# Eight-core scan and expert-retrieval kernel: first-group start regrouped (unread products, rotation rates on GpSimd, third group's statistics split)

### What is the reference?

```python
x = x + attn(layernorm(x))     # x: 8 sequences of 512 tokens, 128 wide
x = x + ffn(layernorm(x))

def attn(x):                   # a complex first-order recurrence, 64 frequencies
    decay = sigmoid(x @ W_decay + b_decay)
    a = decay * (cos(0.1 * freqs) + 1j * sin(0.1 * freqs))
    u = (x @ W_spec)[..., :nf] + 1j * (x @ W_spec)[..., nf:]
    h[t] = a[t] * h[t - 1] + u[t]          # over the 512 tokens of a sequence
    return concat(h.real, h.imag) @ W_out

def ffn(x):                    # product keys: top 8 of 32 on two axes, 8 heads
    q = batchnorm(x @ w_q)                 # over ALL 4096 tokens
    scores, indices = top8(top8(q1 @ keys1) + top8(q2 @ keys2))
    return sum(softmax(scores) * gelu(x . down_embed[indices]) * up_embed[indices])
```

### Which lines change?

The unread products before the first real one go from 10 to 7, and those between the centring and the first spectrum from 2 to 1. The rates are made on GpSimd, in four operations ahead of the fine phases, where VectorE made them in three; VectorE's coarse phases wait for the third of them. On VectorE the third group's `bn_stats` stay ahead of the first scan, while their aggregation and the epsilon (`first_variances`) move behind the first `gsin`. The third group's root moves on GpSimd from ahead of the first `gcos` to behind the second group's sine part.

```diff
@@ semaphores @@
         pool_consts, positions, table_step, tables = sem("pool_consts"), sem("positions"), sem("table_step"), sem("tables")
         ident_done, centre_done, centre_mm, wc_done = sem("ident_done"), sem("centre_done"), sem("centre_mm"), sem("wc_done")
         sines_done, cosines_done = sem("sines_done"), sem("cosines_done")
-        fine_done, sign_done, table_mm, table_done = sem("fine_done"), sem("sign_done"), sem("table_mm"), sem("table_done")
+        rate_done, fine_done, sign_done, table_mm, table_done = sem("rate_done"), sem("fine_done"), sem("sign_done"), sem("table_mm"), sem("table_done")
         first_ready, stats, ready, last_ready, rooted = sem("first_ready"), sem("stats"), sem("ready"), sem("last_ready"), sem("rooted")
         spec_mm, scaled_act, scaled_dve, dec_mm, decay_done = sem("spec_mm"), sem("scaled_act"), sem("scaled_dve"), sem("dec_mm"), sem("decay_done")
         rotated, turned, pin_done, pin_mm = sem("rotated"), sem("turned"), sem("pin_done"), sem("pin_mm")
@@ -262,11 +262,11 @@
 
         LAST, HALF = GROUPS - 1, TILES // 2
         PAIR_ENDS = 7, 14, 18, NP
-        RATE_STEPS, TABLE_STEPS = 3, 9
+        TABLE_STEPS = 6
         FIRST = 3
-        WARM = 10
+        WARM = 7
         BRIDGE = 4
-        GAPS = 2, 6
+        GAPS = 1, 6
         ACT_FIRST = 3
         WIDE_N = 48
         EARLY = 3
@@ -847,9 +847,17 @@
                     pool.wait_ge(ready, k - FIRST + 1)
                     inverse_roots(k, 0 if k < GROUPS else TILES, 2 * TILES if k >= TILES else TILES)
 
+                pool.wait_ge(small_in, 16)
+                pool.tensor_scalar(rates[:, 1, :], freq, 0.1, 1.0 / (2.0 * math.pi), ALU.mult, ALU.mult).then_inc(rate_done, 1)
+                pool.wait_ge(rate_done, 1)
+                pool.tensor_scalar(rates[:, 0, :], rates[:, 1, :], COARSE, None, ALU.add).then_inc(rate_done, 1)
+                pool.wait_ge(rate_done, 2)
+                pool.tensor_scalar(rates[:, 2, :], rates[:, 0, :], COARSE, None, ALU.subtract).then_inc(rate_done, 1)
+                pool.wait_ge(rate_done, 3)
+                pool.tensor_tensor(rates[:, 3, :], rates[:, 1, :], rates[:, 2, :], ALU.subtract).then_inc(rate_done, 1)
                 pool.wait_ge(pool_consts, 1)
-                pool.wait_ge(table_step, RATE_STEPS)
                 pool.wait_ge(positions, 2)
+                pool.wait_ge(rate_done, 4)
                 pool.tensor_tensor(ph[:, 3, :, :], pos[:, :, :], rates[:, 3, :].unsqueeze(1).to_broadcast([P, TILES, F]), ALU.mult).then_inc(fine_done, 1)
                 first_roots(0)
                 for g in range(GROUPS):
@@ -860,6 +868,8 @@
                     pool.tensor_tensor(sin_part[:, g % 2, :, 1, :], scaled[:, g % 2, :, 0:F], sines[:, :, :], ALU.mult).then_inc(turned, 1)
                     if g == 0:
                         first_roots(1)
+                    if g == 1:
+                        first_roots(2)
                     if 0 < g < LAST:
                         pool.wait_ge(rotated, g + 1)
                         pool.wait_ge(turned, g + 1)
@@ -869,7 +879,6 @@
                     if g == 0:
                         pool.wait_ge(out_w_in, 16)
                         pool.tensor_scalar(woutsw[0:F, :], woutsw[0:F, :], -1.0, None, ALU.mult).then_inc(sign_done, 1)
-                        first_roots(2)
                         pool.wait_ge(table_done, 1)
                     else:
                         roots(g + 2)
@@ -974,16 +983,10 @@
                     steps[0] += 1
                     dve.wait_ge(table_step, steps[0])
 
-                def rotation_rates():
-
-                    dve.wait_ge(small_in, 16)
-                    then(dve.tensor_scalar(rates[:, 1, :], freq, 0.1, 1.0 / (2.0 * math.pi), ALU.mult, ALU.mult))
-                    then(dve.tensor_scalar(rates[:, 2, :], rates[:, 1, :], COARSE, COARSE, ALU.add, ALU.subtract))
-                    then(dve.tensor_tensor(rates[:, 3, :], rates[:, 1, :], rates[:, 2, :], ALU.subtract))
-
                 def coarse_phases():
 
                     dve.wait_ge(positions, 2)
+                    dve.wait_ge(rate_done, 3)
                     then(dve.tensor_tensor(ph[:, 0, :, :], pos[:, :, :], rates[:, 2, :].unsqueeze(1).to_broadcast([P, TILES, F]), ALU.mult))
                     then(dve.tensor_scalar(ph[:, 1, :, :], ph[:, 0, :, :], ROUND, ROUND, ALU.add, ALU.subtract))
                     then(dve.tensor_tensor(ph[:, 2, :, :], ph[:, 0, :, :], ph[:, 1, :, :], ALU.subtract))
@@ -1026,7 +1029,6 @@
                         dve.wait_ge(x1_done, g + 1)
                     return statistics(st2, g, half * HALF, (half + 1) * HALF)
 
-                rotation_rates()
                 first_variances(0)
                 coarse_phases()
                 fine_phases()
@@ -1066,7 +1068,7 @@
                         dve.tensor_tensor(pin[:, g % 2, :], cos_part[:, g % 2, :, :, :].rearrange("p c r f -> p (c r f)"),
                                           sin_part[:, g % 2, :, :, :].rearrange("p c r f -> p (c r f)"), ALU.add).then_inc(pin_done, 1)
                     if g == 0:
-                        first_variances(2)
+                        counted1 = statistics1(2)
                     elif g < LAST:
                         aggregated(g + FIRST - 1)
                     if 0 < g and g + FIRST < GROUPS:
@@ -1089,6 +1091,7 @@
                     after(dve, out_mm, g - 1)
                     dve.tensor_tensor(gsin[:, g % 2, :], state[:, g % 2, :], sine_p, ALU.mult).then_inc(gsin_done, 1)
                     if g == 0:
+                        first_variances(2, counted1)
                         counted1 = statistics1(FIRST)
                     elif g < LAST:
                         counted2 = statistics2(g - 1, 1)
```

### What does the profiler show before the change?

One profiled execution on the slowest core, in us unless ns is written; L12 is line 12 of the kernel. 1 busy time (PEld: TensorE's weight loads), 2 busy tenths in 40 slices (PEclk: granted clock), 3 DMA queues, 4 the chain that ended last, 5 costly groups with the idle time before them and its releaser, 6 DMA issues.

```text
span 133.8 us, 3255 instructions; the slowest of 8 cores (132.7 to 133.8 us)
## 1 busy us (share of the span) xinstructions
PE 107.2 (80%) x1070; PEld 89.9 (67%) x1070; DVE 113.9 (85%) x643; ACT 77.4 (58%) x176; POOL 68.1 (51%) x119
## 2 busy tenths in 40 slices
PE   5999997979999999999999996070003997879891
PEld 5988886778988989678988442050003996747890
DVE  1879899999997898973874999999999999999830
ACT  4069524586885967876165353809991114999501
POOL 4416786999899896873290875551006231200000
PEclk9999999999999999999999999965555589999999
DMA  4499899970000000000000000000000000000011
GB/s 128 134 261 294 287 339 329 321 264 7 5 2 0 0 0 7 0 0 0 0 5 0 2 0 0 2 0 0 2 0 0 7 5 0 0 0 5 5 39 39
DMA packets 3472, 8.34 MB, mean 62 GB/s; under 512 B 512, under 2 KB 1024, under 8 KB 3072
## 3 DMA queue, kind: packets, MB, share of 16 engines
q1 hardware_dynamic: 3312, 8.11, 19.2%
q10 hardware_dynamic: 144, 0.03, 0.1%
HBM read 7.88 MB, written 0.26 MB: 61 GB/s over the span
## 4 chain that ended last, share of the span: by engine, by line
PE 50%; DVE 30%; ACT 12%; POOL 3%; issue 2%; POOLq 0%; DVEq 0%; ACTq 0%
PE pair_bank L322 7%; DVE bidx L1185 6%; PE pair_bank L559 5%; PE low_bank L383 5%; PE out_bank L370 4%; PE low_bank L394 3%; DVE X L1250 3%; ACT distance L774 3%; PE out_bank L371 3%; ACT X L779 3%; PE out_bank L582 3%; DVE posu L1200 3%; PE mid_bank L559 3%; DVE best L1178 3%; DVE st L1000 3%; DVE eprod L1219 2%
## 5 line engine op out<-in xcount | busy, mean ns | idle before, releaser
L559 PE MATMUL pair_bank<-Yw,X 128*128 128x48 f16 (+2 forms) x256 | 8.7, 198 | 12.0 <-DVE X L1250 12.0
L559 PEld LDWEIGHTS pair_bank<-Yw,X 128*128 128x128 f16 x256 | 8.5, 106 | 12.4 <-DVE X L1250 12.3
L322 PE MATMUL pair_bank<-wc,xT_sb 128*128 128x256 f32 x64 | 16.4, 381 | 0.0
L834 POOL TENSOR_TENSOR rs<-ve,half_pow 128x4 f32<-128x4 f32 (+2 forms) x12 | 14.5, 1207 | 3.4 <-ACT ve L625 1.9
L636 ACT ACTIVATE scaled<-pair_bank,rs 128x256 f32<-128x256 f32 x31 | 12.6, 473 | 6.0 <-PE pair_bank L322 5.2
L1000 DVE BATCH_NORM_STATS2 st<-x_sb 128x6 f32<-128x128 f32 x60 | 13.5, 278 | 0.2
L370 PE MATMUL out_bank<-out_w_sb,gcos 128*128 128x128 f32 x60 | 12.2, 285 | 1.8 <-POOL gcos L885 1.8
L646 ACT ACTIVATE xn<-x_sb,sh,rs 128x128 f32<-128x128 f32 x30 | 12.3, 486 | 2.3 <-POOL sh L838 2.3
L885 POOL TENSOR_TENSOR gcos<-state,table 128x256 f32<-128x256 f32 x16 | 11.4, 729 | 2.5 <-DVE state L1083 1.8
L322 PEld LDWEIGHTS pair_bank<-wc,xT_sb 128*128 128x128 f32 x64 | 11.0, 190 | 1.1 <-ACT wc L667 0.2
L370 PEld LDWEIGHTS out_bank<-out_w_sb,gcos 128*128 128x128 f32 x60 | 9.1, 191 | 3.8 <-POOL gcos L885 3.6
(11 more groups left out here) (229 smaller groups left out, 288.9 us busy)
## 6 DMA issues: line engine op xcount, KB each, us to landing
x_sb<-x SPq DMA_DIRECT2D x8, 256.0 KB, 8.1
xT_sb<-xT SPq DMA_DIRECT2D x8, 256.0 KB, 9.1
key_sb<-key_w SPq DMA_DIRECT2D x1, 1296.0 KB, 14.0
wq_sb<-query_w SPq DMA_DIRECT2D x1, 1024.0 KB, 16.1
expert_sb<-expert_w SPq DMA_DIRECT2D x1, 1024.0 KB, 18.1
out_dram<-bias SPq DMA_DIRECT2D x2, 128.0 KB, 2.0
out_w_sb<-out_w SPq DMA_DIRECT2D x1, 128.0 KB, 6.1
w_in<-in_w SPq DMA_DIRECT2D x1, 96.0 KB, 2.7
```

Source lines behind the costliest of these rows:

```text
L322: m = pe.matmul(spec_p[c], xT_sb[:, g, c * P:(c + 1) * P], wc[:, :], start=True, stop=True)
L559: ins = pe.matmul(o[:, 0:w], hot(m, b * TB + t), Yt[:, first:first + w], start=(h == 0), stop=(h == 1))
L834: ins = pool.tensor_tensor(rs[:, k, c], ve[:, k, c], half_pow[:, c], ALU.pow)
```

### How long did it take before?

| what | value |
|---|---|
| time, median of 3 runs | 135.52 us (135.5 to 135.96) |
| the profiled execution's own time | 135.61 us |
| span of its slowest core | 133.8 us (the eight: 132.7 to 133.8) |
| TensorE (PE) busy | 107.2 us, 80% of the span |
| VectorE (DVE) busy | 113.9 us, 85% |
| ScalarE (ACT) busy | 77.4 us, 58% |
| GpSimd (POOL) busy | 68.1 us, 51% |
| chain that ended last | PE 50%, DVE 30%, ACT 12%, POOL 3% |

### What happened to the run time?

New time over old: 1.0126, so slower.

| kernel | median | runs | ratio to before, 95% interval |
|---|---|---|---|
| before | 135.63 us (135.5 to 135.96) | 6 | |
| with the change | 137.29 us (137.13 to 137.65) | 6 | 1.0126 [1.0112, 1.0139] |

A forecast was written before the change was run, and what follows sets the result against it. TensorE's chain of waits bounds the start to 15.4 us; from the first gsin VectorE sets the scans' step until about 27 us. Start -0.1 and statistics +0.45 give +0.3 us or somewhat less: 135.7 us, range 134.7 to 136.5 us.

The forecast's parts named there:

- the slower side: Before the first spectrum: TensorE's standstill of about 1 us could stretch it by a microsecond or more; slower by over 0.5%: 0.20.
- The term of the moved statistics: VectorE behind the first gsin: aggregation and epsilon return without slack, delaying the second group's turn and scan, +0.45 us.
- The term of the earlier start: TensorE's start: 1.4 us of unread products go, but the spectrum awaits xT_sb (6.95 us), so only -0.1 us.
- The rates on GpSimd: VectorE before the first statistics: the rates leave it where it waits for TensorE later anyway; no gain at the end.

### Why was the prediction wrong?

**The main cause.** With 7 and 1 unread products in place of 10 and 2, TensorE could still be at the lower of its two levels (1.2 instead of 2.4 GHz) when the first spectrum was due, and one such core sets the time of all eight. In the six measured runs one or two cores were 1.2 us or more later than the rest. The profiled run shows why on its late core: TensorE made the first four spectrum products in 3.75 us instead of 1.99 us, behind a standstill of 0.63 us for the transposed tokens that began before the level had risen. A core of the same run that stood still for 1.10 us after its level had risen made them in 1.96 us. The late core ended at 135.5 us, the next at 134.2 us. With 10 and 2 products put back into the changed kernel the spectrum took 1.97 to 1.99 us on every core, no core stood out, and the time was 136.33 us. With the changed kernel run again beside a new measurement of before (135.55 us), eight of ten runs had no such core and took 135.57 to 135.93 us, and two had one and took 137.19 and 137.5 us. In all, 10 of 30 runs with 7 and 1 products had a late core, and none of the 44 with 10 and 2 whose cores are listed. That the late cores of the runs without a trace are of this kind is read from their spans alone.

**The step that failed.** The prediction named this as the slower side ("TensorE standing still ... could leave it at the slow rate of the first products") but left it out of the sum and out of the range, which ended at 136.5 us. What came was 1.76 us more for those four products on the late core, and 137.29 us. It judged by one core, where the question was whether any of eight would fall to it: what is seldom on one core has eight chances in each run. The row of the granted clock, 1.00 through the start, gave no warning; the durations did, with 4.59 us for 10 products of 128 columns at first, and 1.50 us for 6 later.

The Trainium skill says, in "TensorE: Matmul & The Clock Gate", Part 1, that the number of slow products at the start differs from run to run of one kernel, because the activity monitor does not start with the kernel. The traces here show the same from core to core of one run: with 7 and 1 products, the rates on GpSimd and the statistics in their old place, the spectrum took 1.97 to 1.99 us on five cores and 2.15, 2.37 and 2.54 us on the other three.

**The term of the moved statistics had half its size.** The prediction took 0.45 us, from the 0.49 us that aggregation and epsilon took ahead of the first scan. Behind the first `gsin` they took 0.83 us: from there to the second scan it was 5.30 to 5.32 us in place of 4.48 to 4.50 us, on every core whose rows were read. The direction was right: the scan ahead of them ended sooner, and the time it won became a longer wait for the sine table (0.34 to 0.75 us on core 0). Moved alone into the kernel before, they cost 0.98 us (136.54 against 135.56 us); put back in the changed kernel they gave 0.9 us (134.92 against 135.80 us, the median of the eight runs without a late core). The excess is the epsilon, 0.51 us instead of 0.17 us, which ended 0.02 us behind GpSimd's sine part (16.22 and 16.20 us). That it waits for GpSimd the second group's epsilon shows: in eight profiled runs of eight cores each it took 0.17 us 62 times, and 0.57 us the two times that it began inside a sine part, ending 0.02 and 0.03 us behind that.

The Trainium skill states in "SBUF — State Buffer", section "SBUF: two separate sides", that VectorE and GpSimd share a pair of ports, which an instruction that needs it holds to its end while the other blocks. The three pairs of ends, 0.02 to 0.03 us apart, agree with that.

**The term of the earlier start was too small.** The prediction allowed 0.1 us for fewer products, since on the one core it read the transposed tokens landed at 6.95 us. On core 1 of the same run of the kernel before they landed 3.2 us after their issue instead of 5.3 us, and the spectrum started at 7.59 us, behind `wc` alone. It is such a core that gains. With 7 and 1 products alone in the kernel before, eight of ten runs took 134.85 to 135.16 us, 0.6 us less than before (135.56 us). The rows of that core 1:

```profile
xT_sb<-xT SPq DMA_DIRECT2D x1, 256.0 KB, 3.2
```

```profile
7.16 0.37 ACT L667 COPY wc<-mid_bank 128x256 f32<-128x256 f32 x1 [4.50 <-PE mid_bank L398]
7.59 1.99 PE L322 MATMUL pair_bank<-wc,xT_sb 128*128 128x256 f32 x8
```

**The sum.** Start -0.6 us, statistics +0.9 us: +0.3 us without a late core, and the repeat gave 135.80 against 135.55 us. That this is near the forecast of 135.7 us is two errors that cancel, about 0.5 us each. In the first measurement the late core came on top in all six runs, about 1.5 us more (137.29 against 135.80 us). Why it came so often there was not found out.

**The rates on GpSimd** were rightly given nothing, as far as the runs tell. With 7 and 1 products and the statistics in their old place, the four runs with them took 134.92 us and the eight without them and without a late core 134.92 us, each a median, on two chips. With 10 and 2 products and the statistics moved it was 136.33 us with them and 136.54 us without, and the runs of the two overlap.

### What carries over to other kernels?

Products that nobody reads are paid for at once and earn only on the unlucky core, the one whose TensorE has not yet risen when it must wait, so judge their number by the slowest core of many runs, and read TensorE's level from the duration of a known product where the granted clock says 1.00. On an eight-core kernel read the start on every core before taking a landing time for a bound: the slowest core of one run need not be the one that gains or loses. Work moved from ahead of a wait to behind it cost its full length here, at the length it had beside its new neighbours (0.83 us, where it had been 0.49 us).

### What did the runs show of the hardware that was not expected?

- Two cores with the same timeline to 6.39 us, and standstills of 0.53 and 0.63 us, made the same four products in 1.97 and 3.75 us. A third core of that run stood still for 1.10 us, after its level had risen, and took 1.96 us.
- TensorE could be busy from 1.54 us on without a gap worth naming and still be at the lower level past 7 us: with six unread products behind the centring, their 12 records began at 5.65 us on one core and took 2.54 us, against 1.56 us on another. A record more costs 0.21 us at the lower level (20 took 4.64 us, 14 took 3.36 us) and 0.11 us at the full one (12 took 1.56 us, 4 took 0.66 us), so by an estimate some nine or ten of the twelve ran at the lower level, to about 7.6 us.
- One transfer of 256 KB, issued at the same place of the program, landed 3.2 to 5.3 us after its issue, from core to core of one run.
- A VectorE operation on 4 columns took 0.17 us as a rule, and 0.51 or 0.57 us where it began inside an operation of GpSimd on 256 columns (0.73 us), ending 0.02 or 0.03 us behind it.
